# Two spherical convolutions: shared tiles, first matrices and rows prepared one stage ahead

### Which function is being tuned?

```python
def _L2_conv_ref(x, weight, bias):          # _L3_conv_ref is the same
    gx, gy = compute_maps(H, W, ky, kx, stride=1, dilation=1)   # where each tap lands on the sphere
    v = bilinear_sample(x, gx, gy)          # B, C, H, W, 9
    w = weight.reshape(out_c, in_c, ky * kx)
    y = jnp.einsum('bchwk,ock->bohw', v, w) + bias[None, :, None, None]
    return y
...
    x = x + _L1_conv_ref(_gn(x), L1_conv_fc1_weight, L1_conv_fc1_bias, L1_conv_fc2_weight, L1_conv_fc2_bias)
    x = x + _L2_conv_ref(_gn(x), L2_conv_weight, L2_conv_bias)
    x = x + _L3_conv_ref(_gn(x), L3_conv_weight, L3_conv_bias)
    return x
```

### What was edited?

`SphereTiles` holds the tiles and counters of matrices for both stages and is made before the experts; a spare tile `rest` fills it to a multiple of 4 KB per partition. Rows, pairs, their splits and the output use tiles of the earlier stages (`shared`). A matrix column takes 128 elements of which 104 are used. The last expert loads coefficients, spreads the weights of both stages and builds the matrices of units 0 and 1 of stage a between its own steps; stage a builds those of stage b after its last units. The first rows and the doubled polar rows are issued in the blocks of the statistics.

```diff
+        if meanwhile is not None:
+            block.sync(meanwhile)
...
+                    if last and j < st_.XS:
+                        st_.load_coefs(sp, j, tab)
...
+                    if last and 0 <= s - G0 - 2 < EARLY_GROUPS:
+                        st_.high_group(act, s - G0 - 2)
...
+                    if last and s in (0, 1):
+                        for part in range(3 * s, 3 + 2 * s):
+                            st_.make_wx(dve, 0, part)
+                    if last and 0 <= s - G0 - 1 < EARLY_GROUPS:
+                        st_.build_group(dve, s - G0 - 1)
+                    if last and 0 <= s - G0 - 3 < EARLY_GROUPS:
+                        st_.low_group(dve, s - G0 - 3)
+                    if last and HT - 5 <= s:
+                        st_.make_wx(dve, 1, s - HT + 5)
...
+                    if last and 0 <= s - G0 < EARLY_GROUPS:
+                        st_.spread_group(pool, s - G0)
+            with pool.Fori(0, C - 1) as e:
+                expert(e, False)
+            expert(C - 1, True)
...
+        block.sync(st_.first_rows(0, x2, xd))
...
+class SphereTiles:
...
+    def __init__(self, nc, g, taps, shared):
...
+        self.wx = g.sb("wx", [P, 2, 4, MAXROWS, C, 3])
+        self.tmp = g.sb("tmp", [P, self.GS, self.GR, MAXROWS, C, 3])
+        self.M = g.sb("m", [P, self.GS, self.GR, MAXROWS * C])
+        self.Mp = [g.sb(f"m_{k}", [P, 2, MAXCOLS, P], F32R)[:, :, :, 0:MAXROWS * C] for k in ("high", "low")]
+        self.coef = g.sb("coef", [P, self.CS, MAXCOLS, MAXROWS, 3])
+        tiles = 2 * 4 * MAXROWS * C * 3 + self.GS * self.GR * MAXROWS * C * 4 + 4 * MAXCOLS * P + self.CS * MAXCOLS * MAXROWS * 3
+        self.rest = g.sb("rest", [P, -tiles % (2 * W)])
+        self.xw = shared.pt[:, 0:self.XS * B * W].rearrange("p (s b w) -> p s b w", s=self.XS, b=B)
+        self.xq = shared.pt[:, self.XS * B * W:2 * self.XS * B * W].rearrange("p (s b w) -> p s b w", s=self.XS, b=B)
+        self.qf = shared.tq
+        self.qp = [a[:, 0:self.XS] for a in shared.qk]
...
+    def load_coefs(self, sp, K, tab):
+        n, k = self.columns[K], K % NU
+        if K >= self.CS:
+            sp.wait_ge(self.spread, self.spread_by[self.groups_by[K - self.CS + 1]])
+        src = tab["sphere"][:, self.first_col[k]:self.first_col[k + 1]].rearrange("r s h y -> r (s h y)")
+        sp.dma_start(self.coef[:, K % self.CS, 0:n].rearrange("p s h y -> p (s h y)"),
+                     src.unsqueeze(1).broadcast_to([ROWS, C, n * self.MR * self.KY])).then_inc(self.coef_in[K % self.CS], 16)
...
+    def first_rows(self, conv, xin, xd):
+        def meanwhile(sp):
+            self.load_rows(sp, conv, 0, xin)
+            self.load_rows(sp, conv, 1, xin)
+            for b in range(B):
+                for half, r0 in enumerate((0, H - ROWS)):
+                    for k in range(2):
+                        sp.dma_start(xd[b, half * ROWS:(half + 1) * ROWS, :, k * W:(k + 1) * W],
+                                     xin[b, :, r0:r0 + ROWS, :].rearrange("c r w -> r c w")).then_inc(self.doubled, 16)
+            self.load_rows(sp, conv, 2, xin)
+        return meanwhile
...
+    def spread_group(self, pool, q):
+        K, s0, n = self.groups[q]
+        shifts, extra = SPHERE_UNITS[K % NU][3:5]
+        variants = [kx for kx, _ in shifts] + ([extra[3]] if extra else [])
+        if s0 == 0:
+            pool.wait_ge(self.coef_in[K % self.CS], (K // self.CS + 1) * 16)
+            pool.wait_ge(self.wx_set, 5 * (K // NU + 1))
+        if q >= self.GS:
+            pool.wait_ge(self.built, q - self.GS + 1)
+        for j in range(n):
+            cf = self.coef[:, K % self.CS, s0 + j].rearrange("p h (o y) -> p h o y", o=1).broadcast_to([P, self.MR, C, self.KY])
+            self.nc.gpsimd.tensor_tensor(self.tmp[:, q % self.GS, j], cf, self.wx[:, K // NU, variants[s0 + j]], ALU.mult).then_inc(self.spread, 1)
...
+    def build_group(self, dve, q):
+        n = self.groups[q][2]
+        dve.wait_ge(self.spread, self.spread_by[q + 1])
+        if q >= self.GS:
+            dve.wait_ge(self.high_set, q - self.GS + 1)
+            dve.wait_ge(self.low_set, q - self.GS + 1)
+        whole = self.M[:, q % self.GS, 0:n].rearrange("p s m -> p (s m)")
+        self.nc.vector.tensor_reduce(whole, self.tmp[:, q % self.GS, 0:n].rearrange("p s h o y -> p (s h o) y"), AX_X, ALU.add).then_inc(self.built, 1)
...
+    def low_group(self, dve, q):
+        K, s0, n = self.groups[q]
+        whole = self.M[:, q % self.GS, 0:n]
+        high, low = (m[:, K % 2, s0:s0 + n] for m in self.Mp)
+        dve.wait_ge(self.high_set, q + 1)
+        self.nc.vector.tensor_tensor(low, whole, high.bitcast(F32), ALU.subtract).then_inc(self.low_set, 1)
...
+    last_built = NU + 2 if conv == 0 else NU
...
-            load_coefs(0)
-            load_rows(0)
-            load_coefs(1)
...
-            load_coefs(2)
-            load_rows(2)
             for e in range(outs_by[1]):
                 load_residual(e)
             load_pairs(1)
             load_pairs(2)
             for k in range(NU):
+                if base + k + XS < 2 * NU:
+                    st_.load_coefs(sp, base + k + XS, tab)
                 if k + XS < NU:
-                    load_coefs(k + XS)
                     load_rows(k + XS)
                     load_pairs(k + XS)
...
+            for k in range(2, last_built):
+                if k <= NU:
+                    low_pairs(k - 1)
+                for q in st_.of_unit(base + k):
+                    st_.spread_group(pool, q)
+            if last_built == NU:
+                low_pairs(NU - 1)
...
-            build(0)
             low_rows(0)
-            low_columns(0)
             dve.wait_ge(based, 1)
             nc.vector.tensor_scalar(btb[:, :], pq[0:PO, 1, 0, 0:B], bt[:, 0:1], None, ALU.add).then_inc(based, 1)
             dve.wait_ge(based, 2)
-            build(1)
             low_rows(1)
-            low_columns(1)
             low_rows(2)
...
+                if k + 2 < last_built:
                     build(k + 2)
                 if k + XS < NU:
                     low_rows(k + XS)
-                if k + 2 < NU:
+                if k + 2 < last_built:
                     low_columns(k + 2)
...
-            act.wait_ge(set_up, 9)
-            normalise(0)
-            high_columns(0)
-            normalise(1)
-            high_columns(1)
-            normalise(2)
+            act.wait_ge(set_up, 4)
+            for k in range(XS):
+                normalise(k)
...
+                    pz[:, 0, 0], B * GROUPS, PO, t_out, g.chain, own[0:PO].rearrange("p b g -> p (b g)"), st_.first_rows(conv + 1, xout, xd))
...
+            st_ = SphereTiles(nc, Scope(nc, first_part, "sp"), taps, shared)
             with ExitStack() as c2:
-                experts(nc, c2, x1, io["L1_conv_fc1_weight"], io["L1_conv_fc2_weight"], io["L1_conv_fc2_bias"], x2, t1, eye, t2, shared)
-        with ExitStack() as c2:
-            sphere_conv(nc, c2, "sa", x2, xd, taps[:, 0], bt[:, 0:1], own, x3, t2, tab, t3)
-        with ExitStack() as c2:
-            sphere_conv(nc, c2, "sb", x3, xd, taps[:, 1], bt[:, 1:2], own, out, t3, tab, None)
+                experts(nc, c2, x1, io["L1_conv_fc1_weight"], io["L1_conv_fc2_weight"], io["L1_conv_fc2_bias"], x2, t1, eye, t2, shared, st_, xd, tab)
+            with ExitStack() as c2:
+                sphere_conv(nc, c2, "sa", 0, st_, x2, xd, bt[:, 0:1], own, x3, t2, tab, t3)
+            with ExitStack() as c2:
+                sphere_conv(nc, c2, "sb", 1, st_, x3, xd, bt[:, 1:2], own, out, t3, tab, None)
```

More of the change, by code:

```diff
@@ L161, in shape_tables, with group_stats @@
             "sphere": SPHERE_COEFS, "eye": np.eye(P, dtype=np.float32)}
-def group_stats(nc, mean_i, var_i, avg, ps, n, pin, t, chain, own=None):
+def group_stats(nc, mean_i, var_i, avg, ps, n, pin, t, chain, own=None, meanwhile=None):
     a, b = t["a"][0:pin, 0:n], t["b"][:, 0:n]
@@ L1198, in project_mix, with experts @@
                 pm[:, 0, 0], B * GROUPS, P, t_out, g.chain, own)
-def experts(nc, ctx, x1, fc1, fc2, b2, x2, t_in, eye, t_out, shared):
+def experts(nc, ctx, x1, fc1, fc2, b2, x2, t_in, eye, t_out, shared, st_, xd, tab):
     g = Scope(nc, ctx, "ml")
+    EARLY_GROUPS = st_.groups_by[2]
+    G0 = 2
     BF = B * FH
@@ L1432, in _, with expert @@
             nc.gpsimd.memset(avg[:, :], 1.0 / P).then_inc(avg_set, 1)
-            with pool.Fori(0, C) as e:
+            def expert(e, last):
                 for s in range(HT):
@@ L1456, in experts, with make_wx, load_rows, high_group @@
     group_stats(nc, mv[:, :, 0], mv[:, :, 1], avg[:, :], ps_h[:, 0], B * GROUPS, P, t_out, g.chain)
-def sphere_conv(nc, ctx, name, xin, xd, wl, bt, own, xout, t_in, tab, t_out):
+class SphereTiles:
+    def __init__(self, nc, g, taps, shared):
+        self.nc, self.taps, self.MR, self.KY, self.GR, self.GS, self.CS, self.XS = nc, taps, MAXROWS, 3, 4, 4, 4, 3
+        self.wx = g.sb("wx", [P, 2, 4, MAXROWS, C, 3])
```

(88 more changed lines are left out.)

### Where does the old version spend its time?

One profiled execution on the slowest core, in us unless ns is written; L12 is line 12 of the kernel. 1 busy time (PEld: TensorE's weight loads), 2 busy tenths in 40 slices (PEclk: granted clock), 3 DMA queues, 4 the chain that ended last, 5 costly groups with the idle time before them and its releaser, 6 DMA issues. The chain is left out here.

```text
span 2354.2 us, 36055 instructions
## 1 busy us (share of the span) xinstructions
PE 2117.8 (90%) x13392; PEld 1445.2 (61%) x13392; DVE 1388.0 (59%) x2090; ACT 989.0 (42%) x1817; POOL 1047.1 (44%) x698
## 2 busy tenths in 40 slices
PE   4999799999779999989799899999999948994998
PEld 3889544443754444434587787777877836663676
DVE  5444567774456777534344444444444469986995
ACT  2320155555005555533454453444544435523551
POOL 3430557662054776233133232232322338954894
PEclk9999799999879999999799999999999979997999
DMA  9567301110740000326334324424243158826772
GB/s 326 215 235 245 130 28 42 42 41 19 258 140 19 28 28 28 131 98 235 105 109 143 132 90 148 148 90 148 90 148 132 52 162 212 225 82 176 216 220 66
DMA packets 132946, 305.01 MB, mean 130 GB/s; under 512 B 16720, under 2 KB 28368, under 8 KB 124464
## 3 DMA queue, kind: packets, MB, share of 16 engines
q1 hardware_dynamic: 114608, 269.26, 35.0%
q10 hardware_dynamic: 18176, 33.56, 4.1%
HBM read 222.38 MB, written 67.80 MB: 123 GB/s over the span
## 5 line engine op out<-in xcount | busy, mean ns | idle before, releaser
L1004 DVE TENSOR_REDUCE at_nm<-at_ps_a 128x1 f32<-128x512 f32 x494 | 314.5, 679 | 160.9 <-PE at_ps_a L842 155.0
L1387 DVE TENSOR_TENSOR ml_f_low<-sh_pt,ml_f_high 128x512 fp32r<-128x512 f32 x128 | 177.1, 1384 | 390.2 <-ACT ml_f_high L1362 390.2
L1436 POOL TENSOR_TENSOR ml_ht_low<-ml_hf,ml_ht_high 128x512 fp32r<-128x512 f32 x128 | 166.2, 1298 | 536.5 <-ACT ml_hf L1359 536.5
L942 ACT ACTIVATE sh_pt<-at_ps_c 128x512 f32<-128x512 f32 x512 | 278.0, 595 | 230.4 <-PE at_ps_c L859 230.4
L1358 ACT ACTIVATE ml_ht_high<-ml_ps_h,sh_tq 128x512 fp32r<-128x512 f32 x128 | 88.2, 689 | 378.6 <-PE ml_ps_h L1297 318.1
L1308 PE MATMUL ml_ps_o<-ml_f_high,ml_ht_high 128*128 128x512 f32 x512 | 201.3, 393 | 20.8 <-DVE ml_f_low L1387 11.6
L1297 PE MATMUL ml_ps_h<-sh_qk_high,ml_f_high 128*128 128x512 f32 x512 | 205.6, 402 | 10.3 <-issue 6.9
L1297 PE MATMUL ml_ps_h<-sh_qk_low,ml_f_high 128*128 128x512 f32 x512 | 202.0, 394 | 0.0
L1297 PE MATMUL ml_ps_h<-sh_qk_high,ml_f_low 128*128 128x512 f32 x512 | 201.9, 394 | 0.0
L1308 PE MATMUL ml_ps_o<-ml_f_low,ml_ht_high 128*128 128x512 f32 x512 | 200.0, 391 | 0.0
L1308 PE MATMUL ml_ps_o<-ml_f_high,ml_ht_low 128*128 128x512 f32 x512 | 199.8, 390 | 0.0
(11 more groups left out here) (245 smaller groups left out, 5131.6 us busy)
## 6 DMA issues: line engine op xcount, KB each, us to landing
sh_pt<-in_L_conv_fc_weight SPq DMA_DIRECT2D x64, 1024.0 KB, 4.9
sh_pt<-z_scratch SPq DMA_DIRECT2D x104, 384.0 KB, 3.8
sh_ts<-at_q SPq DMA_DIRECT2D x60, 256.0 KB, 2.4
z_scratch<-pj_z SPq DMA_DIRECT2D x32, 384.0 KB, 2.9
sa_xw<-x SPq DMA_DIRECT2D x36, 256.0 KB, 4.7
sb_xw<-x SPq DMA_DIRECT2D x36, 256.0 KB, 4.8
at_q<-in_x SPq DMA_DIRECT2D x32, 256.0 KB, 3.3
x<-pm_y ACTq DMA_DIRECT2D x32, 256.0 KB, 2.9
```

Of the source, the lines that this page charges most:

```text
L942: nc.scalar.activation(pt[:, t, h], ps_c[:, e % RING], ACT.Exp).then_inc(emptied, 1)
L1004: nc.vector.tensor_reduce(nm[:, g % 2, t, h:h + 1], score_bank(e)[1], AX_X, ALU.max, negate=True).then_inc(maxed, 1)
L1387: nc.vector.tensor_tensor(f2p[1][:, s % 2], f2[:, s // CH % 2, s % CH], f2p[0][:, s % 2].bitcast(F32), ALU.subtract).then_inc(f2_low, 1)
L1436: nc.gpsimd.tensor_tensor(hT[1][:, s % 2], hf[:, s % 2], hT[0][:, s % 2].bitcast(F32), ALU.subtract).then_inc(h_low, 1)
```

### What were the times without the change?

| | us |
|---|---|
| median of 3 runs (lowest, highest) | 2365.83 (2356.12, 2366.67) |
| the profiled execution, its span | 2356.27, 2354.2 |
| TensorE busy in 1700 to 1800 (experts) | 96.54 |
| TensorE, VectorE busy in 1900 to 1930 | 12.53, 21.00 |
| TensorE, VectorE busy in 1930 to 1960 | 18.63, 24.60 |
| TensorE, VectorE busy in 1990 to 2050 (stage a) | 58.74, 59.39 |
| TensorE, VectorE busy in 2100 to 2150 | 27.60, 32.07 |
| TensorE, VectorE busy in 2250 to 2300 (stage b) | 49.41, 49.23 |

### What did the forecast say?

The prediction took TensorE starving at each sphere stage's head, then VectorE pacing stage a and mostly TensorE stage b, as the bound. Gains 7 + 3.5 + 2 = 12.5 us gave 2353 us, range 2337 to 2365.

### What happened to the run time?

The kernel needs nearly the same time, 0.29% less.

The changed kernel takes 2352.42 us (median of 13 runs, 2347.28 to 2358.06) against 2359.94 us for the kernel before (13 runs): ratio 0.9971, 95% interval [0.9961, 0.9981], 7.5 us faster. The profiled execution took 2356.75 us, its span 2355.0, so it is one of the slower runs, while the profiled one of before (2356.27) is one of the faster. The two spans can't be subtracted; positions inside them can, if both are counted from the same event. That event is here the last residual adds of the experts.

The account below looks back on a forecast made before the run.

Parts of the forecast that it names:

- Stage a: Head of the first sphere stage: polar row pairs issued in the statistics go out near 1914.5, 7 us earlier; gain 7 us.
- delay of the scales by the long issues: Stage a's statistics block: issuing costs SP about 8.8 us, so scales come some 6 us later, eating most of unit 0's gain.
- shift the whole rest of the stage: Both sphere stages: what shortens a head shifts the rest of its stage; after the head VectorE paces stage a.
- Stage b: Head of the second sphere stage: copies start some 3.5 us sooner despite the builds ahead of the statistics; gain 3.5 us.
- 3.5 us of builds wedged ahead of the statistics: Between stage a's last unit and its statistics: 2.16 us of reduces plus about 1.4 for high and low parts.
- The last expert: Extra work moved into the last expert costs nothing, as all three engines have room (VectorE under half busy).
- Matmul rate: Sphere matmuls, every 0.232 us against the experts' 0.227: columns 512 bytes apart may close part; estimated 2 us.
- mostly by TensorE: Stage b after its head: paced mostly by TensorE, so the head's 3.5 us gain shifts the rest of the stage.
- faster by over 0.5%: Whole kernel: outcome case of a gain above 0.5%, given chance 0.52.
- within 0.5%: Whole kernel: outcome case of a time within 0.5% of the kernel before, given chance 0.40.

Follow-up runs that it names:

- third trace: The changed kernel, unedited, timed again on the same chip as the other experiments: 2352.18 us, ratio 0.9958 [0.9943, 0.9973].
- the second: The changed kernel, unedited, run once more for another trace: one run, 2361.14 us.
- the first: The changed kernel's original profiled execution, nothing changed against it: 2356.75 us; its median is 2352.42 us, ratio 0.9971.

### Why was the prediction right in its time and its heads, and wrong in its sum?

The main cause of the 7.5 us (2359.94 to 2352.42, ratio 0.9971) is that the polar rows are copied ahead of the stage, in the block of statistics, while the matrices of units 0 and 1 are there already; neither half gains anything alone. With the rows issued late and the matrices early the kernel took 2359.72 us (0.9994), with the rows early and the matrices late 2366.39 us (1.0027, slower). The early rows delay the scales, since the block of statistics waits 7.91 us for the issues on SP (0.53 before); the early matrices take the wx copies, spreads and builds off the way behind those scales. Together unit 0 starts as before (27.0 us after the experts' last adds, 27.6 before) and unit 2 starts 6.8 us sooner (47.3 against 54.1).

- Stage a: 7 us were forecast, with the delay of the scales by the long issues reckoned in. Unit 2 came 6.8 us sooner, and 4.9 in the third of three traces of the changed kernel (49.2; the second, in which one VectorE instruction lasted 13.88 us, is left aside). Right at the head. But the prediction had it shift the whole rest of the stage, and the last sum came only 5.2 and 3.2 us sooner (228.5 and 230.5 against 233.7): the 42 matmuls of the next unit took 11.45 and 11.49 us at a granted clock of 0.85, against 9.93 at 1.00 before, behind a wait of 3.50 and 3.51 us against 2.57.
- Stage b: 3.5 us more, behind 3.5 us of builds wedged ahead of the statistics. The wedge measured 2.8 (from batch statistics to their aggregate 4.11 us, before 1.32). From the last sum of stage a to unit 4 of stage b another 4.6 and 4.4 us were gained. So at that unit the gain was 9.8 us (297.5 against 307.3), and 7.6 in the third trace; 7 + 3.5 = 10.5 was forecast for it. Near enough, the first term too large and the second too small.
- The last expert: its extra work was put at nothing. Right: from the adds of the expert before it to its own took 89.8 us in all three traces of the changed kernel, as before.
- Matmul rate: an estimated 2 us from columns 512 bytes apart. Wrong: it is 0. Thirty sphere matmuls took 6.97 us before and 7.01 after, and with the columns dense again the kernel took 2350.56 us (0.9943 [0.9921, 0.9965]), no slower. The difference between 0.232 us there and 0.227 in the experts has another reason, which stays open.
- The placing of the tiles was not in the sum at all. It gains nothing against the kernel before, but without it the change would have been worth nothing: with both paddings out the experts took 669.6 us between their first and last adds instead of 658.8 (658.9 before), and the kernel 2360.55 us (1.0004).
- The step that failed most is that stage b, "mostly by TensorE", passes on what its head gains. From unit 4 to the end it took 155.3 us in the one trace of before and 161.3, 161.6 and 160.0 in the three traces of the changed kernel. There TensorE waits 2.8 to 3.3 us for the matrices of the first unit of 66 matmuls, for which it didn't wait before, and then its granted clock falls: in the first of them to 0.57 of full speed in the 6 us from 2305, most of them at the lower of its two levels. Those 66 matmuls took 18.05, 18.20 and 17.08 us, against 15.50. What made it wait is VectorE: it must sum, split the next rows and split the columns while TensorE does a short unit of 8.4 us. The six row splits took 7.00 us there, with GpSimd at work beside them nearly throughout; in the trace of before they took 3.02, in part beside an idle GpSimd. Why it went so well there is not shown. That the head is earlier is not the reason: with only one half of the change, unit 4 of stage b starts no sooner than before (308.2 us after the adds with the rows late, 311.9 with the matrices late, 307.3 before), and TensorE waits 2.80 and 3.27 us at the same unit. There the granted clock stays at full speed behind the wait, and the 66 matmuls take 15.56 and 15.59 us.

The Trainium skill (SBUF — State Buffer, Who interferes with whom) says that a VectorE instruction with two inputs in SBUF contends with a GpSimd instruction that reads SBUF. The row splits are of that kind, and the traces agree: six took 1.94 us at the head of stage a with GpSimd idle and 5.57 beside it.

That the time forecast, 2353 us, lies 0.6 us from the measured one is luck. It was reckoned as 12.5 us off a median of three runs, 2365.83; with more runs the kernel before stands at 2359.94, and the gain is 7.5. Of the missing 5.0 us 2.0 are the matmul rate; the other 3.0 lie in the two stages. The likeliest case named, faster by over 0.5%, did not come; within 0.5%, given 0.40, did.

How much of them belongs to the end of stage b stays open. From the adds to the end the first and the third trace of the changed kernel are only 3.8 and 2.9 us shorter than the one of before, less than the medians differ. All seven traces of the changed kernel and its variants have the wait at the unit of 66, that single trace of before hasn't, and it took 3.7 us less than its median. Whether the slower runs of before have it is not known. Set beside the kernel with the rows issued late, whose trace has the same wait (2.80 us), the third trace of the changed kernel is 7.6 us shorter (459.7 against 467.3), about as the medians are (2352.18 against 2359.72). That kernel, as slow as the one before, took 159.1 us from unit 4 to the end; against it the changed kernel loses only 0.9 to 2.5 us there.

### What carries over to other kernels?

Where a stage starts behind two chains, moving one ahead buys nothing until the other follows: undo each half by itself before crediting either. A gain at the head of a pipeline is booked at its end: look there for waits that eat it, in more than one trace of either kernel, and price work that is hung into a block by how long the block must then wait for it. New tiles move all that are allocated behind them, so set the durations of untouched stages beside those of before.

### What did the runs show of the hardware that was not expected?

- The place of the experts' tiles set the rate of their matmuls. With the spare tile ahead of them left out, so that they began 64,064 bytes behind the shared ones instead of 65,536, the first-layer matmuls started mostly every 0.233 us instead of 0.227 at full granted clock, the second-layer ones every 0.229 instead of 0.227 on the mean; over seven experts it came to 10.6 us (669.6 against 659.0). Which property of the place counts is not shown.
- A VectorE row split lasted 13.88 us beside 16 GpSimd instructions without a gap (12.99 of 13.00 us busy); in the other traces the longest at that place was 2.3 us. The Trainium skill (SBUF — State Buffer, SBUF: two separate sides) calls the shared port pair a lock held for one whole instruction; here the wait outlasted many, none of GpSimd's being longer than 2.41 us.
- Behind a wait of about 3 us in a stream of matmuls the granted clock fell in some traces and not in others. At the same unit of 66 matmuls it was 0.72 and 0.57 of full speed over 6 us in two traces of the changed kernel, after waits of 2.81 and 3.30 us, and the unit took up to 2.7 us longer (18.20 against 15.50). In four traces of its variants, after waits of 2.80 to 3.27 us, the unit took 15.5 to 15.6 us.
